# A kernel of feed-forward, attention and feed-forward on one Trainium2 core: float32 copies and GpSimd aggregation in the scan, and another order in the passage to attention

## The chip, the cores and the metric

One core of one Trainium2 chip. The metric is the device time of one execution in microseconds (us): 2141.98, the median of 3 runs (2139.95 to 2144.34).

## The reference, cut to what matters

`x` is 32 x 512 tokens of 256 channels (16384 rows), float32. There are 8 experts, and each takes the 2048 rows with its largest router probability.

```python
x = x + 0.5 * ffn(layernorm(x))       # the first feed-forward
x = x + attention(layernorm(x))       # causal, 512 x 512 per batch, one head of 256
x = x + 0.5 * ffn(layernorm(x))       # the second, same weights

def ffn(x):
    xn = x * rsqrt(mean(x * x) + eps) * norm_weight
    probs = softmax(xn @ router_w.T + router_b)
    gates, idx = top_k(probs.T, 2048)            # 2048 rows for each of 8 experts
    y = gelu(xn[idx] @ fc1.T + b1) @ fc2.T + b2  # 256 -> 1024 -> 256
    return scatter_add(y * gates) / scatter_add(gates)
```

## The kernel before, in words

The five engines each run their own program, written out by hand in order; semaphores join them. A *group* is 512 rows, four tiles of 128; there are 32 groups (NG). The stages are the scan, the routing and feed-forward of layer 0, attention, and the routing and feed-forward of layer 1.

**The scan** normalises every row (the two norms folded into one scale and one bias per row), stores the rows in `z_d` for the expert gathers, and computes the router logits. Groups go in pairs. SP loads 512 KB (L368, eight buffers `xin`) and stores each normalised group (L374). DVE takes statistics (`bn_stats` L937, waits for itself, `bn_aggr` L941). POOL turns mean and variance of a pair into scale and bias by a chain of five linked steps (`row_factors`, L516 to L522, a power at L519). ACT normalises four tiles into one of two buffers `zz` (L684), for which the store of two groups before must have landed, and then copies the group before, already transposed in PSUM, to float16 (`th`, two halves of 128 x 512, L658). DVE subtracts to get the low float16 half (`tl`, L948), four groups behind its statistics. PE transposes eight 128 x 128 float32 blocks per group (`tz`, L1403) and then, for the group before, runs 24 float16 products with 8 columns (`lg`, L1410: high x high, high x low, low x high). DVE adds the bias (L953). PE also multiplies weights here, and at L1381, L1385 and L1388 four or eight float32 products with 8 columns (router columns).

**The feed-forward** goes through 32 chunks of 512 chosen rows, the last four of them expert 7's. In turn m each engine does chunk m's first product (PE `fc1`, ACT gelu L764 and high half, DVE low half L1170) and chunk m-1's second (`fc2`, DVE bias add L1188, ACT scaled output `y_out`, POOL scatter-add L580 of four DMAs into `x1_d`). LAST is 32: turn 31 is the last with a first product, turn 32 has only the second product of chunk 31.

**The passage.** Attention's input is the finished `x1_d`. SP loads group g only when the scatters of chunk 28 + g and all earlier ones have landed (group 2 waits for chunk 30, group 3 for chunk 31) (`final_rows`, then `x_in`, L430); between these loads stand the four DMA transposes of each group's rows (`turned_rows`, L436). For each group: DVE statistics (`first_stats`), POOL `first_factors`, ACT `z_rows` (two halves, L729) and `z_high`, POOL `row_low` (L611), SP `turned_rows`. In the kernel before, `first_factors(0)` stands on POOL behind the scatter of chunk 29 in turn 30. In turn 31 POOL runs `weights` (four gathers), two scatters, `row_low(0)`, two scatters, `first_factors(1)`; in turn 32 two scatters, `row_low(1)`, two scatters, `first_factors(2)`. ACT puts `z_rows(z, 0)`, `z_rows(z, 1)` and `z_high(z)` into slots t = 0, 1, 2 of turns 31 and 32.

**Attention** runs turns c from EARLY = 3 with f = c-3 (PE `u_part`, `v_part`, `router_products`), a = c-4 (`scores`, exponentials, `pt` transposes of the probabilities, `values`), z = c-1 (rows being normalised) and r = c-5. ACT and DVE split u and v into halves (`hi_half`, `v_hi`, `lo_half`, `v_lo`). `u_part(0, m)` reuses the banks that `fc2` wrote, so it waits for the last bias adds. In turn 3 ACT runs `hi_half` twice, `z_rows(2)`, `v_hi(0, 0)`, `z_high(2)`, `v_hi(0, 1)`; the exponentials of turn 4 follow. DVE runs `first_stats(2)` behind `lo_half` in turn 3 and `first_stats(3)` ahead of `lo_half` in turn 4; ACT's `z_rows(3, 0)` stands between the two `hi_half` of turn 4.

Of the kernel before, what the change touches and what calls it, by code (L numbers as in the profile page):

```python
# [53 lines left out]
def macaron(nc, x, wq, wk, wv, wo, wo_t, norm_w, router_t, router_b, fc1_t, fc1_b, fc2_t, fc2_b, out):  # L54
    P = 128
# [45 lines left out]
    with ctx:  # L101
# [39 lines left out]
        rw_h = sb("rw_h", [P, KD, NE], F16)  # L141
        rw_l = sb("rw_l", [P, KD, NE], F16)
# [7 lines left out]
        nt = sb("nt", [P, 3, RING, TG], F32)  # L150
# [93 lines left out]
        zt_h = sb("zt_h", [P, 2, KD, S], F16, att)  # L244
        zt_l = sb("zt_l", [P, 2, KD, S], F16, att)
# [226 lines left out]
        def _(pool):  # L472
# [50 lines left out]

            def scan_turns(i):
                for w in range(WIDE // 2):
                    pool.wait_ge(s_mv, (WIDE // 2) * i + (w + 1))
                    wait(pool, s_z, WIDE * i + 2 * (w - 1))
                    row_factors(2 * w % RING, 2, 2 * w % RING).then_inc(s_scale, 1)
# [19 lines left out]
            def ffn_rows(layer, rows, acc):  # L548
# [44 lines left out]
                for m in range(2, LAST + 1):  # L593
# [4 lines left out]
                    if layer == 0 and m >= LAST - 1:  # L598
                        scatter(m - 1, 0, 2)
                        row_low(m - (LAST - 1))  # L600
                        scatter(m - 1, 2, TG)
                        first_factors(m - (LAST - 1) + 1)
# [3 lines left out]
                    if layer == 0 and m == LAST - 2:  # L606
                        first_factors(0)
# [46 lines left out]
        def _(act):  # L654
# [7 lines left out]
            for k in range(KD):  # L662
                steps.link(copy(rws[:, k, :], rw[:, k, :], scale=nws[:, k:k + 1]))
                steps.link(copy(rw_h[:, k, :], rws[:, k, :]))
# [10 lines left out]
            def th(g, u):  # L675
                for k in range(KD):
                    act.wait_ge(s_tp, KD * g + (k + 1))
                    if k == 0:
                        wait(act, s_lg, g - 1)
                    copy(zt_h[:, u, k, :], ps[u][:, k, :]).then_inc(s_th, 1)  # L680
# [6 lines left out]
            def scan_turns(i):  # L687
                for w in range(WIDE // 2):
                    act.wait_ge(s_scale, (WIDE // 2) * i + (w + 1))
                    for v in range(2):  # L690
# [4 lines left out]
                        if on(g - 1):  # L695
                            th(g - 1, (v - 1) % 2)
# [4 lines left out]
            th(NG - 1, (NG - 1) % 2)  # L701
# [43 lines left out]
            def ffn(layer):  # L745
# [51 lines left out]
                for m in range(LAST + 1):  # L797
                    n = N0 + m
                    ahead, c = n // NC + 1, n % NC
                    for t in range(TG):  # L800
# [12 lines left out]
                        if layer == 0 and m >= LAST - 1:  # L813
                            if t in (0, 1):
                                z_rows(m - (LAST - 1), t)
                            if t == 2:
                                z_high(m - (LAST - 1))
# [24 lines left out]
            def att_turn(c):  # L842
# [20 lines left out]
                if c == EARLY:  # L863
                    hi_half(s_u, f, u_h, s_uh, 1)
                if on(z):
# [8 lines left out]
                if on(f):  # L874
# [7 lines left out]
                if on(f):  # L882
# [13 lines left out]
        def _(dve):  # L896
# [13 lines left out]
            for k in range(KD):  # L910
                link(dve.tensor_tensor(rw_l[:, k, :], rws[:, k, :], rw_h[:, k, :], ALU.subtract))
# [33 lines left out]
            def tl(g, u):  # L945
                for k in range(KD):
                    dve.wait_ge(s_th, KD * g + (k + 1))
# [715 lines left out]
```

## Time and profile before

| | |
|---|---|
| median of 3 runs | 2141.98 us |
| profiled execution | 2142.5 us |
| its span, first to last instruction | 2140.8 us |
| mean granted clock of PE | 0.936 |
| PE / DVE / ACT / POOL busy | 1906.4 / 1399.0 / 1435.7 / 1213.2 us |

The profile is of one execution. Times in rows are microseconds from the start of the span, durations of groups nanoseconds where said. "Idle before" is time in which the engine waited, with what released it. PE is TensorE, DVE VectorE, ACT ScalarE, POOL GpSimd, SP the engine whose queue issues DMAs.

### The profile page before, as it was taken

The page shows a single profiled execution, that of the slowest core. Times are in us where ns is not written, and L with a number is a line of the kernel's source. Part 1 is how long each engine was busy: PE and PEld are TensorE (multiplying, and loading weights), DVE is VectorE, ACT ScalarE, POOL GpSimd, SP SyncE. Part 2 cuts the span into 40 slices and gives each one's busy share as a digit, 9 for nine tenths or more (in the row PEclk, how much of TensorE's full clock was granted, in tenths as well). Part 3 has the DMA queues.
Part 4 walks back from the last instruction along what each step waited for, and adds up shares of the span by engine and source line. Part 5 has one row for each costly group of instructions (what it writes and reads, how often), then busy time and mean ns, then how long its engine had stood idle before and what let it go on. Part 6 is the DMA issues. An engine that isn't in the chain of part 4 may idle for free. (4 is left out here: it accounts for less than half of the span.)

```text
span 2140.8 us, 40864 instructions
## 1 busy us (share of the span) xinstructions
PE 1906.4 (89%) x14740; PEld 1339.3 (63%) x14740; DVE 1399.0 (65%) x3900; ACT 1435.7 (67%) x2800; POOL 1213.2 (57%) x1366
## 2 busy tenths in 40 slices
PE   4742899999999999989999999318999999999997
PEld 3630566666666666667777777205666666666665
DVE  6978865555555554378888888688655555555542
ACT  6964666667666666478888887545676666666763
POOL 4302487676766767644444443114776767676765
PEclk8655999999999999999999999759999999999999
DMA  8885466565555545455555564213565646555543
GB/s 294 303 294 158 95 115 111 88 128 86 105 114 97 99 73 81 74 131 156 156 156 158 149 151 117 91 28 104 112 106 95 125 86 108 103 91 108 85 70 40
DMA packets 354059, 259.03 MB, mean 121 GB/s; under 512 B 229440, under 2 KB 333120, under 8 KB 353600
## 3 DMA queue, kind: packets, MB, share of 16 engines
q1 hardware_dynamic: 296512, 189.12, 32.8%
q0 software_dynamic: 57344, 67.29, 21.3%
q8 instruction: 117, 1.92, 0.4%
q14 instruction: 86, 0.70, 0.1%
HBM read 121.03 MB, written 101.71 MB: 104 GB/s over the span
## 5 line engine op out<-in xcount | busy, mean ns | idle before, releaser
L1170 DVE SCALAR_TENSOR_TENSOR hid_l<-hf,hid_h 128x512 f16<-128x512 f32 x512 | 355.6, 699 | 443.5 <-ACT hid_h L658 441.4
L1360 PE MATMUL ps<-w_h,hid_h 128*128 128x256 f16 x2048 | 559.8, 273 | 3.6 <-DVE hid_l L1170 3.6
L1361 PE MATMUL ps<-w_l,hid_h 128*128 128x256 f16 x2048 | 559.7, 273 | 0.0
L1362 PE MATMUL ps<-w_h,hid_l 128*128 128x256 f16 x2048 | 559.6, 273 | 0.0
L764 ACT ACTIVATE hf<-ps,b 128x512 f32<-128x512 f32 x512 | 346.6, 677 | 96.8 <-PE ps L1362 91.8
L1360 PE MATMUL ps<-xt,w_h 128*128 128x512 f16 x1024 | 391.5, 382 | 16.4 <-DMA xt<-xs 13.2
L560 POOL DMA_INDIRECT xe<-z_d,tok x256 | 270.3, 1056 | 230.5 <-DVE gate_at L1152 153.1
L1361 PE MATMUL ps<-xt,w_h 128*128 128x512 f16 x1024 | 391.2, 382 | 0.0
L1362 PE MATMUL ps<-xt,w_l 128*128 128x512 f16 x1024 | 391.0, 382 | 0.0
L658 ACT ACTIVATE ys<-yb,weight 128x256 f32<-128x256 f32 x256 | 128.0, 506 | 347.9 <-DVE yb L1188 335.7
L658 ACT ACTIVATE hid_h<-hf 128x512 f16<-128x512 f32 x512 | 322.4, 630 | 16.2
L570 POOL DMA_INDIRECT weight<-gate_d,gate_at x256 | 257.5, 1006 | 86.9 <-issue 77.4
L580 POOL DMA_INDIRECT out<-ys,tok x128 | 207.1, 1618 | 116.1 <-ACT ys L658 80.7
L580 POOL DMA_INDIRECT x_d<-ys,tok x128 | 209.3, 1635 | 111.4 <-ACT ys L658 78.9
L1360 PEld LDWEIGHTS ps<-w_h,hid_h 128*128 128x128 f16 x2048 | 200.9, 98 | 54.2 <-DVE hid_l L1170 3.8
L1361 PEld LDWEIGHTS ps<-w_l,hid_h 128*128 128x128 f16 x2048 | 200.8, 98 | 50.3 <-issue 0.3
L1362 PEld LDWEIGHTS ps<-w_h,hid_l 128*128 128x128 f16 x2048 | 200.8, 98 | 23.7
L1362 PEld LDWEIGHTS ps<-xt,w_l 128*128 128x128 f16 x1024 | 100.8, 98 | 122.9 <-issue 3.6
L1360 PEld LDWEIGHTS ps<-xt,w_h 128*128 128x128 f16 x1024 | 101.1, 99 | 112.9 <-DMA xt<-xs 13.8
L1188 DVE TENSOR_TENSOR yb<-ps,b_now 128x256 f32<-128x256 f32 x256 | 107.9, 422 | 92.3 <-PE ps L1362 92.1
L1361 PEld LDWEIGHTS ps<-xt,w_h 128*128 128x128 f16 x1024 | 100.8, 98 | 94.8 <-issue 2.8
L516 POOL TENSOR_TENSOR nt<-mv,minus_one 128x4 f32<-128x4 f32 (+1 forms) x80 | 17.2, 215 | 238.9 <-DVE mv L941 230.5
(279 smaller groups left out, 3715.2 us busy)
## 6 DMA issues: line engine op xcount, KB each, us to landing
w_st<-fc_t SPq DMA_DIRECT2D x32, 1024.0 KB, 5.8
xin<-x SPq DMA_DIRECT2D x32, 512.0 KB, 5.5
z_d<-zz SPq DMA_DIRECT2D x32, 512.0 KB, 3.8
xa<-x_d SPq DMA_DIRECT2D x32, 512.0 KB, 4.5
out<-x SPq DMA_DIRECT2D x32, 512.0 KB, 5.2
z_d<-z SPq DMA_DIRECT2D x32, 512.0 KB, 6.0
xe<-z_d,tok POOLq DMA_INDIRECT x256, 3.2
xt<-xs SPq DMA_TRANSPOSE x256
```

What stands on the lines that cost most here:

```text
L516: steps.done(pool.tensor_tensor(minus_m, m, minus_one[:, 0:n, :], ALU.mult))
L560: pool.indirect_dma_start(xe[:, n % 2, t, :], None, rows, bass.IndirectOffsetOnAxis(ap=tok[:, E % 3, k:k + 1].bitcast(U32), axis=0)).then_ ...
L570: pool.indirect_dma_start(weight[:, E % 3, k:k + 1], None, gate_d, bass.IndirectOffsetOnAxis(ap=gate_at[:, E % 3, k:k + 1].bitcast(U32), a ...
L580: pool.indirect_dma_start(acc, bass.IndirectOffsetOnAxis(ap=tok[:, E % 3, k:k + 1].bitcast(U32), axis=0), ys[:, n % 2, t, :], None, comput ...
L658: return act.activation(dst, src, ACT.Copy, **kw)
L764: act.activation(hf[:, f % HF, :], bank(FC1[f % 3]), ACT.Gelu, bias=b1[:, e, f:f + 1], scale=1.0 / WS).then_inc(s_gelu, 1)
L1170: dve.scalar_tensor_tensor(hid_l[:, n % 2, f, :], hf[:, f % HF, :], HS, hid_h[:, n % 2, f, :], ALU.mult, ALU.subtract).then_inc(s_hl, 1)
L1188: dve.tensor_tensor(yb[:, n % 2, t, :], bank(4 + t % 2)[:, 0:D], b2_now[:, n // NC % 2], ALU.add).then_inc(s_yb, 1)
L1360: pe.matmul(dst, lh, rh, start=first, stop=False)
L1361: pe.matmul(dst, lh, rl, start=False, stop=False)
L1362: return pe.matmul(dst, ll, rh, start=False, stop=last)
```

## The change

In the scan, ACT copies one half of the transposed group in float32 and DVE the other; the products are float32 with the unsplit weights, 8 per group; DVE runs `bn_stats` alone, without waiting for itself, and POOL combines the even and odd statistics of a pair of groups. The float16 splits of the router weights are dropped. In the passage, POOL runs `first_factors(0)` ahead of chunk 29's scatter, three scatters ahead of `row_low(0)`, and `first_factors(2)` ahead of the last two scatters; ACT's rows of group 0 move from slots 0, 1, 2 of turn 31 to slots 1, 2, 3, with an exponential of a constant after the last; ACT's `v_hi(0)` stands ahead of `z_rows(2)`; DVE's `first_stats(2)` stands in turn 32, slot 2, ahead of the last bias add; PE's `u_part(1)` stands ahead of `pt(0)`.

```diff
-        zt_h = sb("zt_h", [P, 2, KD, S], F16, att)
-        zt_l = sb("zt_l", [P, 2, KD, S], F16, att)
+        zt = sb("zt", [P, 2, KD, S], F32, att)
...
+            def pair_factors(at):
+
+                pair = slice(at, at + 2)
+                even, odd = ([bst[:, pair, :, first + k] for k in range(2)] for first in (1, 4))
+                total, apart_by, spread, square, part, c, half = (nt[:, k, pair, :] for k in range(7))
+                steps.done(pool.tensor_tensor(apart_by, even[0], odd[0], ALU.subtract))
+                steps.done(pool.tensor_tensor(spread, even[1], odd[1], ALU.add))
+                steps.done(pool.tensor_tensor(total, even[0], odd[0], ALU.add))
+                steps.sync()
+                steps.done(pool.tensor_tensor(square, apart_by, apart_by, ALU.mult))
+                steps.done(pool.tensor_scalar(part, spread, 4.0 / D, 4.0 * EPS * EPS / (1.0 + EPS), ALU.mult, ALU.add))
+                steps.done(pool.tensor_tensor(half, total, minus_half[:, :, :], ALU.mult))
+                steps.sync()
+                steps.link(pool.tensor_tensor(c, square, part, ALU.add))
+                steps.link(pool.tensor_scalar(c, c, (1.0 + EPS) / 4.0, 0.0, ALU.mult, ALU.add))
+                steps.link(pool.tensor_tensor(zs[:, pair, :], c, minus_half[:, :, :], ALU.pow))
+                return pool.tensor_tensor(zb[:, pair, :], half, zs[:, pair, :], ALU.mult)
+
             def scan_turns(i):
                 for w in range(WIDE // 2):
                     pool.wait_ge(s_mv, (WIDE // 2) * i + (w + 1))
                     wait(pool, s_z, WIDE * i + 2 * (w - 1))
-                    row_factors(2 * w % RING, 2, 2 * w % RING).then_inc(s_scale, 1)
+                    pair_factors(2 * w % RING).then_inc(s_scale, 1)
...
-                    if layer == 0 and m >= LAST - 1:
+                    if layer == 0 and m == LAST - 2:
+                        first_factors(0)
+                    if layer == 0 and m == LAST - 1:
+                        scatter(m - 1, 0, TG - 1)
+                        row_low(0)
+                        scatter(m - 1, TG - 1, TG)
+                        first_factors(1)
+                    elif layer == 0 and m == LAST:
                         scatter(m - 1, 0, 2)
-                        row_low(m - (LAST - 1))
+                        row_low(1)
+                        first_factors(2)
                         scatter(m - 1, 2, TG)
-                        first_factors(m - (LAST - 1) + 1)
                     else:
                         for n in scattered(m):
                             scatter(N0 + n)
-                    if layer == 0 and m == LAST - 2:
-                        first_factors(0)
...
-            def th(g, u):
-                for k in range(KD):
-                    act.wait_ge(s_tp, KD * g + (k + 1))
-                    if k == 0:
-                        wait(act, s_lg, g - 1)
-                    copy(zt_h[:, u, k, :], ps[u][:, k, :]).then_inc(s_th, 1)
+            def first_half(g, u):
+                act.wait_ge(s_tp, KD * g + 1)
+                wait(act, s_lg, g - 1)
+                copy(zt[:, u, 0, :], ps[u][:, 0, :]).then_inc(s_th, 1)
...
-                            th(g - 1, (v - 1) % 2)
+                            first_half(g - 1, (v - 1) % 2)
...
-                        if layer == 0 and m >= LAST - 1:
+                        if layer == 0 and m == LAST - 1:
+                            if t in (1, 2):
+                                z_rows(0, t - 1)
+                            if t == 3:
+                                z_high(0)
+                                act.activation(warm[:, :], ones[:, 0:1], ACT.Exp)
+                        if layer == 0 and m == LAST:
                             if t in (0, 1):
-                                z_rows(m - (LAST - 1), t)
+                                z_rows(1, t)
                             if t == 2:
-                                z_high(m - (LAST - 1))
+                                z_high(1)
...
                     hi_half(s_u, f, u_h, s_uh, 0)
                 if c == EARLY:
                     hi_half(s_u, f, u_h, s_uh, 1)
+                    v_hi(f, 0)
+                    v_hi(f, 1)
                 if on(z):
                     z_rows(z, 0)
                 if on(f) and c > EARLY:
@@ -871,7 +896,7 @@
                     pth(a, 3)
                 if on(z):
                     z_rows(z, 1)
-                if on(f):
+                if on(f) and c > EARLY:
                     v_hi(f, 0)
                 if on(z):
                     z_high(z)
@@ -879,7 +904,7 @@
                     act.wait_ge(s_scale2, r + 1)
                     wait(act, s_zst[r % 2], 16 * (NG // 2) + 16 * (r // 2))
                     rows(z2[:, r % 2], x2[:, r % 2], 2 + r % 2, WIDE + r % 2, (0, 1))
-                if on(f):
+                if on(f) and c > EARLY:
                     v_hi(f, 1)
                 if on(r):
                     rows(z2[:, r % 2], x2[:, r % 2], 2 + r % 2, WIDE + r % 2, (2, 3)).then_inc(s_z2, 1)
...
-            def tl(g, u):
-                for k in range(KD):
-                    dve.wait_ge(s_th, KD * g + (k + 1))
-                    dve.tensor_tensor(zt_l[:, u, k, :], ps[u][:, k, :], zt_h[:, u, k, :], ALU.subtract).then_inc(s_tl, 1)
+            def scan_stats(src, turn):
+                for t in range(TG):
+                    last = dve.bn_stats(bst[:, turn, t, :], src[:, t, 0:D])
+                return last
+
+            def second_half(g, u):
+                dve.wait_ge(s_tp, KD * (g + 1))
+                wait(dve, s_lg, g - 1)
+                dve.tensor_copy(zt[:, u, 1, :], ps[u][:, 1, :]).then_inc(s_tl, 1)
...
-                        last = stats(xin[:, 2 * w + v], (2 * w + v) % RING)
+                        last = scan_stats(xin[:, 2 * w + v], (2 * w + v) % RING)
                     last.then_inc(s_mv, 1)
                     for v in range(2):
                         if on(g + v - 6):
                             group_logits(g + v - 6, 6 + v)
                         if on(g + v - 4):
-                            tl(g + v - 4, v)
+                            second_half(g + v - 4, v)
...
+                        if layer == 0 and (m, t) == (LAST, 2):
+                            first_stats(2)
...
-                if c == EARLY:
-                    first_stats(EARLY - 1)
...
-            def logit_products(b, hi, lo):
+            def logit_products(b, columns):
                 for t in range(TG):
                     for k in range(KD):
-                        for n, (a, w) in enumerate(((hi, rw_h), (hi, rw_l), (lo, rw_h))):
-                            last = pe.matmul(bank(b)[:, t * NE:(t + 1) * NE], a[:, k, t * P:(t + 1) * P], w[:, k, :],
-                                             start=(k == 0 and n == 0), stop=(k == KD - 1 and n == 2))
+                        last = pe.matmul(bank(b)[:, t * NE:(t + 1) * NE], columns[:, k, t * P:(t + 1) * P], rws[:, k, :],
+                                         start=(k == 0), stop=(k == KD - 1))
...
-                transposes(ps[v], zz[:, v], s_tp, lambda k: wait(pe, s_tl, KD * (g - 2) + (k + 1)), in_runs)
+                transposes(ps[v], zz[:, v], s_tp, lambda k: wait(pe, (s_th, s_tl)[k], g - 1), in_runs)
 
             def lg(g, v):
-                pe.wait_ge(s_tl, KD * (g + 1))
+                pe.wait_ge(s_th, g + 1)
+                pe.wait_ge(s_tl, g + 1)
                 wait(pe, s_lge, g - 1)
-                logit_products(6 + v, zt_h[:, v], zt_l[:, v]).then_inc(s_lg, 1)
+                logit_products(6 + v, zt[:, v]).then_inc(s_lg, 1)
...
+                if c == EARLY + 1:
+                    u_part(f, 0)
+                    u_part(f, 1)
                 if on(a):
                     pt(a, 0)
                     pt(a, 1)
-                if on(f):
+                if on(f) and c != EARLY + 1:
```

## Rows read from the trace of the kernel before

**Rows 1.** Busy time while loads run: PE, PEld, DVE, ACT, POOL; PEclk, DMA share, GB/s

```profile
28.00:100.00 72.00, 51.58 (x675) 46.38 (x676) 62.81 (x230) 66.28 (x135) 25.26 (x54) 0.67 0.91 318
```

**Rows 2.** Timeline of SP's queue: stores of group 3, and of groups 24 to 31

```profile
29.50 0.33 SPq L374 DMA_DIRECT2D z_d<-zz  x1
...
98.84 24.25 SPq L374 DMA_DIRECT2D z_d<-zz  x8
```

**Rows 3.** DMA issues from 28 to 100 us: count, KB each, median us to landing

```profile
z_d<-zz SPq DMA_DIRECT2D x22, 512.0 KB, 4.0
```

**Rows 4.** Timeline of ACT: start, length; two groups in a row

```profile
106.98 2.07 ACT L684 ACTIVATE zz<-xin,zb,zs 128x256 f32<-128x256 f32 x4
...
109.90 2.08 ACT L684 ACTIVATE zz<-xin,zb,zs 128x256 f32<-128x256 f32 x4
```

**Rows 5.** Group of DVE's low halves, 0 to 140 us: busy, mean ns, idle before

```profile
L948 DVE TENSOR_TENSOR zt_l<-ps,zt_h 128x512 f16<-128x512 f32 x64 | 41.1, 682 | 14.0 <-ACT zt_h L658 14.0
```

**Rows 6.** Timeline of PE: warm transposes; first product, cold transposes; float32 router columns

```profile
40.41 1.09 PE L1403 MATMUL ps<-ident,zz 128*128 128x128 f32 x8 [0.36 <-ACT zz L684]
...
106.02 0.19 PE L1410 MATMUL ps<-rw_h,zt_h 128*128 128x8 f16 x1 [0.80 <-DVE zt_l L948]
...
106.68 1.95 PE L1403 MATMUL ps<-ident,zz 128*128 128x128 f32 x8
...
113.57 1.85 PE L1385 MATMUL ps<-r,wst 128*128 128x8 f32 x8
```

**Rows 7.** Busy time of two neighbouring stretches, columns as in rows 1

```profile
68.00:72.00 4.00, 4.00 (x62) 3.94 (x59) 3.85 (x14) 3.10 (x7) 1.12 (x2) 0.51 1.00 305
72.00:76.00 4.00, 2.42 (x43) 2.12 (x42) 3.85 (x14) 3.72 (x9) 2.40 (x5) 0.91 0.85 278
```

**Rows 8.** Timeline of POOL: first and last step of the first pair's factors

```profile
11.67 0.20 POOL L516 TENSOR_TENSOR nt<-mv,minus_one 128x8 f32<-128x8 f32 x1
...
14.15 0.20 POOL L522 TENSOR_TENSOR zb<-nt,zs 128x8 f32<-128x8 f32 x1
```

**Rows 9.** Timeline of PE in the passage: the matmuls after its three long waits

```profile
876.00 0.39 PE L1360 MATMUL ps<-xt,w_h 128*128 128x512 f16 x1 [1.41 <-ACT hf L764]
...
888.85 0.40 PE L1360 MATMUL ps<-w_h,hid_h 128*128 128x256 f16 x1 [3.56 <-DVE hid_l L1170]
...
916.71 1.15 PE L1553 MATMUL ps<-ident,pr 128*128 128x128 f32 x3 [4.87 <-ACT pr L850]
```

**Rows 10.** Timeline of ACT in the passage: two waits for POOL, one table load

```profile
874.28 1.09 ACT L729 ACTIVATE zz<-xa,zb,zs 128x256 f32<-128x256 f32 x2 [5.11 <-POOL zb L522]
...
910.83 2.07 ACT L729 ACTIVATE zz<-xa,zb,zs 128x256 f32<-128x256 f32 x4 [5.35 <-POOL zb L522]
...
914.90 1.28 ACT L850 ACT_TABLE_LOAD   x1
```

**Rows 11.** Timeline of POOL in the passage: first scatter of chunk 29, last of chunk 31

```profile
864.69 1.62 POOL L580 DMA_INDIRECT x_d<-ys,tok  x1 [8.01 <-ACT ys L658]
...
905.82 1.56 POOL L580 DMA_INDIRECT x_d<-ys,tok  x1 [0.30 <-issue]
```

**Rows 12.** Timeline of DVE in the passage: statistics 0, last two bias adds, statistics 3

```profile
864.79 0.38 DVE L941 BATCH_NORM_AGGREGATE mv<-bst 128x2 f32<-128x6 f32 x4
...
899.67 0.42 DVE L1188 TENSOR_TENSOR yb<-ps,b_now 128x256 f32<-128x256 f32 x1 [2.19 <-PE ps L1362]
902.29 0.42 DVE L1188 TENSOR_TENSOR yb<-ps,b_now 128x256 f32<-128x256 f32 x1 [2.19 <-PE ps L1362]
...
918.82 1.40 DVE L937 BATCH_NORM_STATS2 bst<-xa 128x6 f32<-128x256 f32 x4
```

**Rows 13.** Timeline of SP's queue in the passage: transposes 0, load 2, loads 3 to 5

```profile
887.68 6.34 SPq L436 DMA_TRANSPOSE zc<-zr  x4
894.44 0.36 SPq L430 DMA_DIRECT2D xa<-x_d  x1
...
912.48 1.47 SPq L430 DMA_DIRECT2D xa<-x_d  x3
```

More of the change, by code:

```diff
@@ L140, in macaron @@
         rws = sb("rws", [P, KD, NE], F32)
-        rw_h = sb("rw_h", [P, KD, NE], F16)
-        rw_l = sb("rw_l", [P, KD, NE], F16)
         g_h = sb("g_h", [P, KD, D], F16)
@@ L149, in macaron @@
         bst = sb("bst", [P, RING, TG, 6], F32)
-        nt = sb("nt", [P, 3, RING, TG], F32)
+        nt = sb("nt", [P, 7, RING, TG], F32)
         zs = sb("zs", [P, WIDE + 2, TG], F32)
@@ L663, in _ @@
                 steps.link(copy(rws[:, k, :], rw[:, k, :], scale=nws[:, k:k + 1]))
-                steps.link(copy(rw_h[:, k, :], rws[:, k, :]))
             copy(nbias[:, 0:1], nws[:, 0:1]).then_inc(s_split, 1)
@@ L700, in _ @@
                     attention_weights()
-            th(NG - 1, (NG - 1) % 2)
+            first_half(NG - 1, (NG - 1) % 2)
             stage_end(act, 1)
@@ L909, in _ @@
             link(dve.tensor_scalar(same_neg[:, :], same_one[:, :], -1.0, None, ALU.mult))
-            for k in range(KD):
-                link(dve.tensor_tensor(rw_l[:, k, :], rws[:, k, :], rw_h[:, k, :], ALU.subtract))
             def attention_weights():
@@ L942, in stats @@
                 return last
-            def tl(g, u):
-                for k in range(KD):
-                    dve.wait_ge(s_th, KD * g + (k + 1))
-                    dve.tensor_tensor(zt_l[:, u, k, :], ps[u][:, k, :], zt_h[:, u, k, :], ALU.subtract).then_inc(s_tl, 1)
+            def scan_stats(src, turn):
[6 more added lines that the diff above has]
+                dve.tensor_copy(zt[:, u, 1, :], ps[u][:, 1, :]).then_inc(s_tl, 1)
             def group_logits(g, b, earlier=0):
@@ L977, in _ @@
                 if g < NG + 4:
-                    tl(g - 4, g % 2)
+                    second_half(g - 4, g % 2)
             router_columns(3)
```

## The prediction, made before the changed kernel was run

> **What bounds the kernel now.** I first read the busy time by stretches. The change touches two places, the scan at the start (up to about 128 us) and the passage from the first feed-forward to attention (864 to 931 us); all else is untouched.
>
> In the scan, while inputs are still loading [rows 1], nothing is far from full: ACT 66.28 of 72 us, DVE 62.81, DMA share 0.91, and PE 51.58 at a mean granted clock of 0.67. The pace is read from SP's queue, which issues one store of normalised rows per group: from 29.50 to 98.84 us 21 groups pass [rows 2], 3.30 us each; the last eight issues, when no loads are left, span 24.25 us, so seven steps take 23.9, or 3.42 each. ACT alone needs 2.92 where nothing holds it [rows 4].
>
> In the passage I read PE's idle time, then backwards. PE waits 1.41, 3.56 and 4.87 us [rows 9]. ACT waits 5.11 us for a factor from POOL inside the last expert turn [rows 10]: the statistics were ready at 865.17 [rows 12], but POOL was issuing the four scatters of the turn before, from 864.69 [rows 11]. So the last hidden blocks come late, PE idles, and the second product then starts at the lower clock. The second wait of this kind, 5.35 us [rows 10], holds group 2's rows and, queued behind them on ACT, the halves of v and the first exponentials: that is PE's 4.87.
>
> **The change in the scan.** *ACT* loses one of two PSUM copies per group: 2.92 less half of the 0.85 us that two copies add to 2.07 [rows 4] is 2.5. *DVE* loses two subtractions of 682 ns [rows 5] and four aggregations, and gains one 128x512 copy from PSUM. The trace has no such DVE copy; from below nothing, from above the 682 ns of the subtraction that reads the same bank. I take 682, the nearest row. Either way DVE's need of 2.9 a group (62.81 over 21.8 groups) falls to about 2, and it stops being a limit.
>
> *POOL* gains the aggregation. Its chain for a pair of groups runs from 11.67 to 14.35 us, 2.7, with steps of 0.20 [rows 8]; six steps more are 1.2 at most, less what overlaps: I take 1.05, so 3.75. A pair takes over 6 us, so in the steady part ACT's work covers this; at ACT's own limit a pair would still last 5.0. At the very start nothing covers it, as POOL's constants end later than the first statistics: **+1.05**.
>
> *PE* loses 24 float16 products (0.66 us, from 106.02 to 106.68) and gains eight in float32 with eight columns. The nearest row has exactly that shape: eight take 1.85 us at the lower clock [rows 6]. Eight transposes take 1.95 there and 1.09 at the upper level. Without the tail of the last instruction of each, about 0.2 us (an estimate), a group costs PE 3.4 us at 1.2 GHz. At 2.4 GHz the products are bounded by 0.9 and 1.85; I take 1.0, as the transposes nearly halve, so 2.0 a group. Between these two lies the question, because the DMA needs 3.0: 3.30 times 0.91.
>
> What the clock does: in 68 to 72 us PE was busy 4.00 of 4 at 0.51, and the next stretch was granted 0.91 [rows 7]. With 3.4 us of work arriving every 3.1 us PE never idles at the lower level, so I expect the clock to rise, PE to catch up and idle, and the clock to fall again; the mean of 3.4 and 2.0 is 2.7, under the DMA's need. The Trainium skill (TensorE: Matmul & The Clock Gate, Part 4: PE-mode transpose) says that transposes do not engage the full clock as other matmuls do, which speaks against this change; the sum by it is that of the first rival. Eight transposes in 1.09 us at 40.41 [rows 6] show at least that they run at the upper level once it is granted.
>
> *What is late next* is the DMA. Normalised rows have two buffers, so two groups cannot pass faster than one normalise, the issue and a landing: 2.07 + 0.1 + 4.0 [rows 3, 4], 6.2 us, 3.1 a group. A DMA share of 0.97 gives 3.1 too. So 21 groups gain 0.20 each: **-4.2**. The ends are 0.30 a group (share 1.0: -6.3) and nothing.
>
> In the last seven steps no loads run. ACT would allow 2.5, PE 2.0 to 3.4 plus 1.85 for the router columns that sit there [rows 6]. I take 3.0 a group: **-2.9** (ends -6.4 and +2). The tail after the last group gains the long products (1.85 for 0.66) and loses a subtraction that waited for ACT's copy (0.68): about **+0.4**. The weight splits dropped before the scan count for nothing, since POOL's constants end later. The scan sums to +1.05 - 4.2 - 2.9 + 0.4 = **-5.6**.
>
> **The change in the passage.** First factors (0) now precede the four scatters, and ACT's rows of group 0 move one slot later. The factors take 2.9 us (2.7 and one step) from 865.2 on, so ACT finds them ready and both 1.41 and 3.56 go: the second product of the last turn can start at 883.9 (888.85 - 3.56 - 1.41) and takes four blocks of 2.62 (902.29 - 899.67, [rows 12]), to 894.4. That is almost 8 us early, and most of it is not kept. The four scatters go 3 us later; of the next four three precede the low half of rows 0, and its high half on ACT stands behind the last gelu. So SP's four transposes, which started at 887.68 and took 6.34 [rows 13], start near 889 and end near 894.5, and the load of group 2 queued behind them leaves no earlier than now (894.44). Statistics (2) now stand in DVE's queue ahead of the last bias add. The load lands after about 4 us, the statistics take 1.9 more, and the bias add, ready at 894.4, goes near 900.4. Queued behind it are ACT's last scaled output and the copies of u, and PE's second half of u: they come only 1 to 2 us earlier than now. PE idles 2 and 3 us here instead, and may lose its clock.
>
> The v halves ahead of group 2's rows, the Exp table load (1.28 us [rows 10], behind the last gelu, hidden by the second product) and u(1) ahead of the probabilities' transposes let the first exponentials start near 912 rather than 916, and PE works through its 4.87 of idle. But the turn's second half hangs on group 3: last scatter (905.82 [rows 11]), load (912.48 [rows 13]), statistics 3 (918.82 [rows 12]), factors, rows 3 on ACT, and u's second half queued behind those. First factors (2) now stand before the last two scatters and are fed by the statistics of 900.4, so the last scatter moves only to about 905.2, the load to 911, and statistics 3 to 916.2, where the moved probability copies are done as well. 918.82 - 916.2, rounded down: **-2.4**; ends -6 (the load of group 2 a full wait earlier) and +3 (that load late, below).
>
> **Sum.** -5.6 - 2.4 = -8.0. Against the profiled execution's 2142.5 us (span 2140.8 and 1.7 around it) that is 2134.5; the runs' median, 2142.0, lies 0.5 lower, so 2134.0. About 0.2%, 4.3 us, is what a measurement of this kernel can tell from no change.
>
> **The rivals.** *PE stays at the lower clock* (slower). Place: the transposes and the float32 products; price 3.5 us a group with a little waiting. It decides from the point where PE's need exceeds 3.30, the present pace. Then 21 x 0.20 = +4.2, the end 7 x 3.5 + 1.85 - 23.9 = +2.4, start and tail +1.4: +8, less 2.4, 2147.6. For it: the mean of 0.67 with PE busy 72% [rows 1]. Against: [rows 7], and that a full PE never pauses. Chance 0.13. The rule of the Trainium skill named above would make this the outcome; the trace agrees with it as far as that mean goes, not in 68 to 76 us.
>
> *The load of group 2 is late.* If it lands after about 902, the bias add queued behind its statistics comes later than now and every further microsecond is paid: at 4 us late the passage is +3, and with a weak scan (-2) the time is 2143. Chance 0.05.
>
> *The DMA gives little.* A share of 0.91 may be all that mixed loads and stores reach: pace 3.25 and then 3.3, +1.05 - 1.0 - 0.8 + 0.4 = -0.4, with the passage -2.8: 2139.2. For it: the share is 1.00 and 0.85 in neighbouring stretches [rows 7], so it is uneven rather than short of work. Chance 0.17.
>
> *More than I take.* Full DMA share (-6.3), the end at ACT's 2.5 (-6.4), start and tail +1.4, passage -5: -16, 2126. For it: the last groups have nothing else to wait for. Against: the router columns and the clock. Chance 0.15.
>
> **How the numbers follow.** My forecast has 0.50, its own range 2129 to 2138. Nearly all of it and the last rival are faster by more than 4.3: 0.65 together; the DMA rival and most of the late load give 0.20 for no change; the clock's rival and the rest of the late load 0.15 for slower. The range 2124 to 2145 takes in the ends of the DMA and the passage and leaves out most of the slower rival and the far end of the best.
>
> **What would show it.** Right: stores paced at about 3.1 us with a DMA share near 0.97; the granted clock swinging; DVE and ACT idle in the scan; no ACT wait on POOL near 869; the second product over by 895; then DVE waiting for the load of group 2 ahead of the last bias add. Wrong: PE without idle at clock 0.5 through the scan (the first rival), ACT waiting for POOL's factors in the steady scan, or the first full attention turn more than 6 us earlier, counted from the end of the routing.

## The result, and the profile after

The changed kernel takes 2197.59 us (median of 8 runs, 2193.85 to 2200.86) against 2141.70 for the kernel before (8 runs beside it): ratio 1.0251, interval 1.0235 to 1.0267. I forecast 2134.0. The time lies outside the range and far beyond the rival on the slower side.

Where it went is best seen by stretches that end at the same event in every kernel. The scan ends when SP can issue the first weight load (`w_st`); the routing and feed-forward end at the load of group 0 for attention; the passage ends at DVE's first maximum of attention's turn 5. All are read from the timeline.

| kernel (one profile each) | scan | to the load of group 0 | passage | rest of the span |
|---|---|---|---|---|
| before | 128.58 | 725.93 | 77.12 | 1209.17 |
| after | 185.94 | 723.74 | 75.75 | 1212.27 |

So the scan lost 57.4 us and the passage gained 1.4. The second and fourth stretch are not touched by the change; over all profiles of this study they move between 723.5 and 727.9 and between 1208.0 and 1214.6, and this jitter is why a few microseconds are read here from the stretch, not from the whole.

SP's timeline of the kernel after, which answers to [rows 2] (start, duration, instruction; the fused line is the last eight stores):

```profile
36.35 0.33 SPq L371 DMA_DIRECT2D z_d<-zz  x1
45.15 0.33 SPq L371 DMA_DIRECT2D z_d<-zz  x1
...
61.09 0.33 SPq L371 DMA_DIRECT2D z_d<-zz  x1
...
116.19 0.33 SPq L371 DMA_DIRECT2D z_d<-zz  x1
...
132.13 37.07 SPq L371 DMA_DIRECT2D z_d<-zz  x8
169.25 0.61 SPq L380 DMA_DIRECT2D x_d<-x  x1
185.94 0.39 SPq L391 DMA_DIRECT2D w_st<-fc_t  x1
```

From 61.09 to 116.19 eleven groups pass, 5.01 us each, where it was 3.30. By stretches of the windows view (columns: PE, PEld, DVE, ACT, POOL busy with instructions, granted clock, DMA share, GB/s), to be held against [rows 1]:

```profile
40.00:60.00 20.00, 20.00 (x120) 19.68 (x119) 9.17 (x25) 13.03 (x28) 6.10 (x21) 0.68 0.68 232
60.00:80.00 20.00, 20.00 (x97) 20.00 (x97) 9.89 (x28) 10.63 (x21) 5.60 (x18) 0.50 0.61 209
100.00:120.00 20.00, 20.00 (x98) 20.00 (x97) 7.01 (x22) 9.78 (x19) 4.65 (x12) 0.50 0.62 209
140.00:160.00 20.00, 20.00 (x96) 20.00 (x97) 5.89 (x16) 10.09 (x19) 5.44 (x14) 0.50 0.25 105
```

ACT and DVE are idle for about half of the time or more, and the DMA share is 0.6 while loads run: PE alone is full, at the lower clock, for over 120 us. What fills it, by groups of PE's instructions up to 200 us and in its timeline (whose last row ends with the window, inside a group's sixteen records):

```profile
L1437 PE MATMUL ps<-rws,zt 128*128 128x8 f32 x512 | 106.5, 346 | 0.0
L1431 PE MATMUL ps<-ident,zz 128*128 128x128 f32 x256 | 60.3, 415 | 19.2 <-ACT zz L701 19.2
```
```profile
42.83 1.82 PE L1437 MATMUL ps<-rws,zt 128*128 128x8 f32 x15
44.50 1.07 PE L1431 MATMUL ps<-ident,zz 128*128 128x128 f32 x8
45.41 1.85 PE L1437 MATMUL ps<-rws,zt 128*128 128x8 f32 x16
47.12 1.76 PE L1431 MATMUL ps<-ident,zz 128*128 128x128 f32 x8
48.67 3.42 PE L1437 MATMUL ps<-rws,zt 128*128 128x8 f32 x16
51.95 1.95 PE L1431 MATMUL ps<-ident,zz 128*128 128x128 f32 x8
53.69 1.50 PE L1437 MATMUL ps<-rws,zt 128*128 128x8 f32 x7
```

Two things are to be seen. The code issues eight products for each of 32 groups, 256 in all; the trace has 512. A float32 product that is no transpose stands there as two records, sixteen a group, while the 256 transposes are 256 records. And at 47 us the clock falls with PE busy without a pause: sixteen records go from 1.85 to 3.42 us. From there a group is 53.69 - 48.67 = 5.02 us of PE, which is the pace of the stores.

### The profile page after: what moved, and what is told of

Same layout as the page of the kernel before. It is cut to its first block and busy times, and to the rows that moved or that the text cites. A ratio compares the mean times of both kernels' runs of the same rounds, so it can differ in the third digit from the quotient of the medians.

```text
span 2197.7 us, 40237 instructions
## 1 busy us (share of the span) xinstructions
PE 1990.0 (91%) x14484; PEld 1429.7 (65%) x14484; DVE 1370.4 (62%) x3738; ACT 1423.7 (65%) x2767; POOL 1229.8 (56%) x1446
## 5 line engine op out<-in xcount | busy, mean ns | idle before, releaser
L1388 PE MATMUL ps<-w_h,hid_h 128*128 128x256 f16 x2048 | 558.3, 273 | 0.0
L1388 PE MATMUL ps<-xt,w_h 128*128 128x512 f16 x1024 | 391.7, 383 | 16.4 <-DMA xt<-xs 14.5
L1388 PEld LDWEIGHTS ps<-w_h,hid_h 128*128 128x128 f16 x2048 | 200.3, 98 | 50.0 <-DVE hid_l L1198 0.3
L1388 PEld LDWEIGHTS ps<-xt,w_h 128*128 128x128 f16 x1024 | 101.1, 99 | 112.7 <-DMA xt<-xs 15.1
L1194 DVE TENSOR_TENSOR xs<-xe,xs 128x256 f16<-128x256 f32 x256 | 92.0, 419 | 63.1 <-ACT xs L678 63.1
```

Source lines behind the costliest of these rows:

```text
L1194: dve.tensor_tensor(xs[:, t, 1, :], xe[:, n % 2, t, :], xs[:, t, 0, :], ALU.subtract).then_inc(s_xsl, 1)
L1388: pe.matmul(dst, lh, rh, start=first, stop=False)
```

## The experiments

Theory: the loss is PE's, made of two terms, the doubled price of the float32 products and a clock that a full PE does not get back; the passage works as predicted but is blocked. Rivals: another loop sets the pace of 5.0 (copies, POOL's longer chain); the passage is part of the loss; the clock or the price alone is the cause. "Before" beside each run was timed on the same chip.

**Half of the products.**
```diff
                 for t in range(TG):
-                    for k in range(KD):
-                        last = pe.matmul(bank(b)[:, t * NE:(t + 1) * NE], columns[:, k, t * P:(t + 1) * P], rws[:, k, :],
-                                         start=(k == 0), stop=(k == KD - 1))
+                    last = pe.matmul(bank(b)[:, t * NE:(t + 1) * NE], columns[:, t % KD, t * P:(t + 1) * P], rws[:, t % KD, :],
+                                     start=True, stop=True)
```


> The changed kernel with four float32 products per group instead of eight: each tile uses one half of the channels, so the logits are of half the sum. Theory (TensorE's price of the float32 products sets the pace): records per group fall from 24 to 16, at 0.208 us each at the lower clock 3.3 us, so stores pace at 3.3 to 3.5 us instead of 5.0, and the time falls by 32 x 1.5 to 1.65, to 2145 to 2150. Rival (the loop through the copies on ACT and DVE, or POOL's chain, sets the pace): pace and time stay within 10 us of 2197.6.

2151.78 us (one run) beside 2145.02 for before. Here and in the next run the logits choose other rows, so the scan is what counts; the stretches behind it, 724.15 and 725.30, lie within the jitter above. The windows view:
```profile
60.00:80.00 20.00, 20.00 (x98) 20.00 (x97) 13.82 (x40) 16.45 (x33) 10.67 (x34) 0.50 0.94 331
80.00:100.00 20.00, 20.00 (x99) 20.00 (x98) 12.53 (x37) 15.97 (x31) 9.63 (x28) 0.50 0.94 322
```
Stores from 52.62 to 100.66 us: 15 groups, 3.20 each; scan 135.69. Eight records less a group brought 1.8 us: the price is confirmed, and the rival loops are out, as copies and POOL's chain are unchanged here. This kernel has just the load that I had priced, eight records a group, and PE, full for 60 us, still stays at 0.50.

**Two products of 16 columns.** The same place:
```diff
-                for t in range(TG):
-                    for k in range(KD):
...
+                for t in (0, 2):
+                    last = pe.matmul(bank(b)[:, t * NE:(t + 2) * NE], columns[:, t // 2, t * P:(t + 1) * P], rws[:, :, :],
+                                     start=True, stop=True)
```

> The changed kernel with two float32 products of 16 columns per group: the logits of half of the rows are left out and the rest are of half the sum. Theory (TensorE's price): 12 records per group, 2.5 us at the lower clock, under the 3.0 that the transfers need; so the transfers set a pace of 3.1 (time 2134, the sum of my prediction), and nothing but the products stood in its way. Rival (the DMA gives little): pace 3.25 to 3.3 and 2138 to 2142. Rival (not TensorE): pace stays near 5.0.

2138.79 (one run) beside 2145.02; scan 122.23, 6.35 under before. Stores from 52.28 to 98.86: 15 groups, 3.11 each; the last eight take 19.39. With PE out of the way (15.56 and 15.91 of 20 us busy in 60 to 100) the rest of the change gives what it was to give. The clock behaves otherwise here, too. PE's timeline:
```profile
105.12 1.97 PE L1431 MATMUL ps<-ident,zz 128*128 128x128 f32 x8
106.89 0.88 PE L1436 MATMUL ps<-rws,zt 128*128 128x16 f32 x4
107.60 1.79 PE L1431 MATMUL ps<-ident,zz 128*128 128x128 f32 x8
109.23 0.52 PE L1436 MATMUL ps<-rws,zt 128*128 128x16 f32 x4
```
With nothing but transposes and these products behind it, the granted clock goes up at 109 us (0.50 from 104 to 108, 0.86 from 108 to 112), as it does near 82 and 119 us. It is down again by 87 and by 113 us, each time behind a pause of over 1 us.

**Two wide products more.** The changed kernel with, ahead of each group's products,
```diff
+                for _ in range(2):
+                    pe.matmul(bank(6 + v)[:, 32:512], wide_ones[:, 0:P], wide_ones[:, 0:480], start=True, stop=True)
```


> The changed kernel with two float16 products of 480 columns more per group, ahead of the float32 ones; nobody reads what they give. Theory (the clock that stays at 0.50 is half of the loss, and other matrix work brings it back): granted clock near 1.00 in the scan, 24 records at 0.114 us and two of 0.2 are 3.1 us a group, the pace is 3.2 to 3.4, and the time falls to 2138 to 2146 although TensorE has more to do. Rival (nothing in this loop raises the clock): two more of 0.4 us a group at the lower level, pace 5.8, time 2218 to 2228.

2146.09 (one run) beside 2145.02: 1.1 us over before, where the changed kernel lies 55.9 over it. Windows and PE's timeline:
```profile
60.00:80.00 20.00, 20.00 (x174) 19.10 (x173) 14.29 (x42) 16.23 (x32) 11.35 (x37) 1.00 0.95 342
```
```profile
35.89 3.70 PE L1402 MATMUL ps<-wst 128*128 128x256 f32 x16
...
101.18 1.09 PE L1433 MATMUL ps<-ident,zz 128*128 128x128 f32 x8 [0.89 <-ACT zz L702]
...
104.22 1.07 PE L1433 MATMUL ps<-ident,zz 128*128 128x128 f32 x8
105.13 0.57 PE L1455 MATMUL ps<-wide_ones 128*128 128x480 f16 x2
105.53 1.85 PE L1439 MATMUL ps<-rws,zt 128*128 128x8 f32 x16
107.23 1.07 PE L1433 MATMUL ps<-ident,zz 128*128 128x128 f32 x8
```
PE is as full as before, does more, and does it at the upper level. But a group is 107.23 - 104.22 = 3.01 us of PE, 2.6 without the wide products, where I took 2.0. Scan 130.19, 1.6 over before: repairing the clock in this way, at 0.40 us a group for the wide products, gives back nearly all of the loss, and no gain.

**One wide product**, with the passage unblocked as below.
```diff
-                for _ in range(2):
+                for _ in range(1):
```

> The changed kernel with one more float16 product of 480 columns per group instead of two, and the passage as in the run beside it. Theory (one is enough to hold the clock, and with the clock up TensorE still sets the pace where no loads are left): granted clock near 1.00 from 60 to 110 us, 2.8 us a group after the last load instead of 3.0, scan 1.5 to 2 us shorter than with two; with the passage's 2 to 3 the time is 3 to 4 us under the run with two, ratio to before 0.998 to 0.9995. Rival (one is not enough): clock 0.50, 5.4 us a group, 60 to 70 us slower than before.

The rival: 2207.15, ratio 1.0300 (1.0287 to 1.0313).
```profile
52.00:56.00 4.00, 4.00 (x38) 3.96 (x36) 3.92 (x11) 3.39 (x7) 2.24 (x5) 1.00 0.87 285
56.00:60.00 4.00, 4.00 (x32) 3.98 (x32) 2.56 (x9) 2.65 (x6) 2.84 (x8) 0.84 0.99 396
60.00:64.00 4.00, 4.00 (x21) 3.87 (x20) 1.80 (x6) 4.00 (x9) 1.47 (x8) 0.50 0.89 298
```
The upper level lasts some 12 us longer than in the changed kernel and is then lost, and the pace is 5.4. My theory that one is enough was wrong.

**Two wide products in groups 0 to 15 only**, passage unblocked.
```diff
-                for _ in range(2):
+                for _ in range(2 if g < 16 else 0):
```

> The changed kernel with the two float16 products of 480 columns in groups 0 to 15 only; passage with the last bias add unblocked. Theory (the clock follows what TensorE runs at the time; transposes and float32 products of 8 columns alone do not keep it, however busy it is): near 1.00 while the wide products are there, 0.50 within a few microseconds of the last one (at about 70 us), with TensorE busy without a pause on both sides; the stores then pace at 5.0 us, and the time is 2143 to 2148 plus 15 groups x 1.8, 2168 to 2175. Rival (once up, an unbroken stream keeps it up): clock 1.00 to the end of the scan, 2.6 us a group after the last load, 2136 to 2142.

2176.52 (one run) beside 2144.98. PE's timeline at the end of the wide products:
```profile
79.56 0.57 PE L1455 MATMUL ps<-wide_ones 128*128 128x480 f16 x2
79.96 1.85 PE L1439 MATMUL ps<-rws,zt 128*128 128x8 f32 x16
82.46 1.09 PE L1433 MATMUL ps<-ident,zz 128*128 128x128 f32 x8 [0.65 <-ACT zz L702]
83.39 1.88 PE L1439 MATMUL ps<-rws,zt 128*128 128x8 f32 x16
85.11 1.95 PE L1433 MATMUL ps<-ident,zz 128*128 128x128 f32 x8
86.86 3.42 PE L1439 MATMUL ps<-rws,zt 128*128 128x8 f32 x16
```
The last wide product is at 79.6 us, later than I put it, as group 15 comes later; by 85 everything lasts twice as long. The clock went with the wide products, after one pause of 0.65 us. The pause alone does not explain it: in the run with two wide products in every group PE paused 0.89 us at 101 us, and the level stayed.

**The passage alone**, on the scan of before.

> The passage of the change alone, on the scan of before. Theory (the prediction's second half): the second product of the last turn ends about 8 us earlier, most of it is given back ahead of the last bias add, and the time is 1.4 to 2.4 us under the kernel before, ratio 0.9989 to 0.9993; DVE waits some 6 us for the load of group 2 ahead of the last bias add. Rival (load of group 2 late): 0 to 3 us slower. Other rival (the passage is itself part of the loss): over 5 us slower.

2144.58 beside 2145.02, ratio 0.9995 (0.9984 to 1.0005): the time cannot tell it from nothing. The passage can: 75.89 us against 77.12, and 75.6 to 76.0 in the three kernels above that carry it unaltered. DVE's timeline:
```profile
892.22 0.42 DVE L1201 TENSOR_TENSOR yb<-ps,b_now 128x256 f32<-128x256 f32 x1 [2.20 <-PE ps L1375]
898.99 1.41 DVE L950 BATCH_NORM_STATS2 bst<-xa 128x6 f32<-128x256 f32 x4 [6.35 <-DMA xa<-x_d]
...
901.10 0.42 DVE L1201 TENSOR_TENSOR yb<-ps,b_now 128x256 f32<-128x256 f32 x1 [0.18 <-issue]
...
915.16 1.40 DVE L950 BATCH_NORM_STATS2 bst<-xa 128x6 f32<-128x256 f32 x4
```

**The passage unblocked**, on the scan of before.
```diff
                         row_low(1)
-                        first_factors(2)
                         scatter(m - 1, 2, TG)
+                        first_factors(2)
...
-                        if layer == 0 and (m, t) == (LAST, 2):
+                        if layer == 0 and (m, t) == (LAST, 3):
                             first_stats(2)
```


> The passage of the change on the scan of before, with two of its moves altered: the statistics of group 2 stand behind the last bias add instead of ahead of it, and POOL's factors of group 2 behind the last two scatters, as before the change. Theory (what blocks the passage's gain is the last bias add queued behind the load of group 2, as the prediction has it): no 6.35 us wait ahead of the last bias add, the last scatter at about 902 instead of 906.3, the load of group 3 at about 907.5 instead of 910.25, its statistics at 912.4 instead of 915.2, and the time 2 to 3 us under the passage as changed, 3 to 4.5 under the kernel before (ratio 0.998 to 0.9986). Rival (the factors of group 2 come 3 us later and take that back): within 1 us of the passage as changed, ratio 0.9992 to 1.000.

2141.47 beside 2144.64, ratio 0.9987 (0.9977 to 0.9996); passage 73.58. DVE again:
```profile
893.43 0.42 DVE L1201 TENSOR_TENSOR yb<-ps,b_now 128x256 f32<-128x256 f32 x1 [2.20 <-PE ps L1375]
897.61 1.41 DVE L950 BATCH_NORM_STATS2 bst<-xa 128x6 f32<-128x256 f32 x4 [3.75 <-DMA xa<-x_d]
...
912.58 1.40 DVE L950 BATCH_NORM_STATS2 bst<-xa 128x6 f32<-128x256 f32 x4
```
Counted from the load of group 0 (854.90 and 853.48 in these two profiles) the last bias add comes 6.2 us sooner, the last scatter 4.5, the load of group 3 3.8; its statistics, behind other work on DVE, 1.2. The passage gains 2.3 more: these 1.2, and 1.1 behind those statistics, where products run less long at the lower clock (granted 0.73 and 1.00 in 69 to 72 and 72 to 75 us from the load of group 0, for 0.50 and 0.67). So the block is shown, and its price is small.

**Wide products and the unblocked passage together.**

> The changed kernel with two float16 products of 480 columns in every group and the passage with the last bias add unblocked: all of the change but the clock and the block. Theory: scan 1 to 2 us longer than before (as in the run with two and the passage as changed), passage 3.5 us shorter, so 1 to 3 us under the kernel before, ratio 0.9985 to 0.9997. Rival (the passage's gain is not additive): ratio 1.000 to 1.001.

2153.56 beside 2144.98, ratio 1.0047 (1.0030 to 1.0064): slower, against my theory. The granted clock was 1.00 from 60 to 120 us, but the scan took 133.86 (in the profile, of the fastest of the four runs, 2149.31): with the loads over, a group is still 2.9 us, and from the copy behind the last store to the weight load PE's backlog takes 10.96 us where it was 5.45. The passage was 75.97; in this profile the four transposes of group 0's rows took 6.52 us instead of 5.17, and ACT waited 2.27 us for them. With four times to one, this run says more of two wide products than the one above: also at the full clock the changed scan loses, as long as it carries the wide products. Without them a group would be some 2.6 us of PE (3.01 less 0.40, an estimate), under the 3.1 of the transfers; no run here holds the clock up without them.

**The aggregation on GpSimd alone**: float16 products and copies of before, `pair_factors` of the change on POOL, passage unblocked; and the same kernel once more.
```diff
-                        last = stats(xin[:, 2 * w + v], (2 * w + v) % RING)
+                        last = scan_stats(xin[:, 2 * w + v], (2 * w + v) % RING)
...
-                    row_factors(2 * w % RING, 2, 2 * w % RING).then_inc(s_scale, 1)
+                    pair_factors(2 * w % RING).then_inc(s_scale, 1)
```

> The float16 products and copies of before, but the statistics combined on GpSimd as in the change; passage as in the first run of this call. Theory (ACT sets the pace of the scan of before: in 40 to 100 us it waits only 3.5 of 60 us, so freeing DVE gives nothing there, and POOL's longer chain costs about 1 us at the start): 0 to 1.5 us slower than the first run of this call. Rival (DVE's statistics are part of the pace): 3 to 6 us faster than it.

> The run with the aggregation alone once more, as the neighbour of the run before it on the same chip. Both theories: 73.4 us from the load of group 0 to the scores of turn 5, ratio 0.997 to 0.999.

Ratio 0.9978 (0.9968 to 0.9988), then 0.9973 (0.9963 to 0.9983). Against the run without it the median is 2.4 us less, but the scans are 127.20 and 128.83 against 127.34, and the intervals overlap: neither theory is shown; if there is an effect, it is too small to place. Only the start is plain: the first store leaves at 17.80 and 17.81, where it left at 16.48.

**ACT's order in turn 4**, on the kernel just named.
```diff
-                if on(z):
+                if on(z) and c != EARLY + 1:
                     z_rows(z, 0)
...
                     pth(a, 3)
+                if on(z) and c == EARLY + 1:
+                    z_rows(z, 0)
```


> As the run with the aggregation alone (float16 products, unblocked passage), but in attention's turn 4 ACT's first rows of group 3 stand behind the second half of u and the last two copies of the probabilities instead of ahead of them. Theory (the rest of the passage's gain is lost where these copies queue behind rows that wait 3.5 us for POOL's factor of group 3: TensorE then idles 3.9 us ahead of its last values and works the next 4 us at the lower clock): that idle falls under 1 us, the clock stays near 1.00 from 920 to 928, and from the load of group 0 to the scores of turn 5 it is 69.5 to 71.5 us instead of 73.4; time 2 to 4 us less, ratio 0.996 to 0.997. Rival (group 3's rows, now 1 to 2 us later, take it back): the stretch stays within 1 us of 73.4.

2130.28 beside 2139.10 for its neighbour and 2143.84 for before: ratio 0.9940 (0.9923 to 0.9957). The passage is 68.02 us against 73.45, and turn 6 follows after 12.68 instead of 13.77. The windows of the neighbour, then of this kernel, both from about 62 to 70 us after the load of group 0 (853.97 and 849.86):
```profile
916.00:920.00 4.00, 0.98 (x9) 0.63 (x7) 1.08 (x4) 2.75 (x6) 1.05 (x3) 1.00 0.63 164
920.00:924.00 4.00, 3.12 (x18) 2.32 (x19) 3.85 (x11) 2.09 (x4) 1.84 (x1) 0.69 0.00 2
```
```profile
912.00:916.00 4.00, 4.00 (x58) 3.60 (x57) 2.48 (x7) 3.46 (x7) 0.95 (x1) 1.00 0.62 166
916.00:920.00 4.00, 4.00 (x34) 2.61 (x31) 3.75 (x17) 1.45 (x6) 3.10 (x7) 1.00 0.23 46
```
The rows still wait for POOL (1.91 us), but the copies no longer stand behind them. This is the fastest kernel of the study, and it beats both. Not all of the 5.43 us is the order's: the first maximum of turn 4, ahead of the altered place, already comes 50.78 us after the load of group 0 instead of 52.45. The granted clock there, 45 to 51 us after that load, was 1.00 in this profile and 0.85, then 0.59 in the neighbour's; why was not traced. That leaves 3.76 us behind it, and 1.09 in turn 6.

All stretches, one profile each:

| kernel | scan | passage |
|---|---|---|
| half of the products | 135.69 | 75.61 |
| two products | 122.23 | 75.77 |
| two wide | 130.19 | 76.00 |
| one wide, unblocked | 188.04 | 73.59 |
| two wide to group 15, unblocked | 163.96 | 73.69 |
| two wide, unblocked | 133.86 | 75.97 |
| passage alone | 128.46 | 75.89 |
| unblocked alone | 127.34 | 73.58 |
| aggregation, and again | 127.20, 128.83 | 73.44, 73.45 |
| ACT's order | 126.35 | 68.02 |

## Why the prediction was wrong

**The price of the float32 products: the first step that failed.** I took [rows 6], "eight take 1.85 us", for eight products. The row L1385 x8 counts records, and the code there issues four (two halves by two). The term was 1.85 us a group at the lower clock and is 3.4; PE's need was 3.4 and is 5.0. The count was to be had from the kernel before: x16 on L1372 belongs to eight products, too. (The "four or eight" float32 products of L1381, L1385 and L1388 in the words on the kernel before are records as well: two and four products.) The Trainium skill (FP8 and Floating Point Precision, TensorE Precision Notes) says that true float32 takes four passes through the array. The trace agrees on wide ones: 16 records of 256 columns took 3.53 us at the upper level (35.89 to 39.42 above), 0.44 for each of the eight products, and four passes of 256 columns at 2.4 GHz are 0.43 (an estimate from that page).

**The clock: the second.** I argued from [rows 7] that a PE that never idles is granted the upper level. It was not: 20.00 of 20 us busy at 0.50, for over 120 us here and for 60 us with half of the products. In the changed kernel eight transposes went from 1.97 us to 1.04 across the 256-column weight products (36 to 42 us), and back 5 us after them. In [rows 7] a full stretch at 0.51 did come before one at 0.91, but with other work in it. Groups of PE's instructions from 68 to 72 us of the kernel before, two of four:
```profile
L1403 PE MATMUL ps<-ident,zz 128*128 128x128 f32 x14 | 3.3, 409 | 0.0
L1410 PE MATMUL ps<-rw_h,zt_h 128*128 128x8 f16 x16 | 1.5, 172 | 3.1 <-DVE zt_l L948 3.1
```
Between the transposes stood float16 products, just those that the change takes out; the row said nothing of float32 ones. The Trainium skill (TensorE: Matmul & The Clock Gate, Why this matters for your kernels) asks for a TensorE kept busy to get the full clock; here the measurement differs. The Trainium skill (TensorE: Matmul & The Clock Gate, Part 4: PE-mode transpose), in the rule that the prediction weighed and set aside, says that transposes do not count as busy in the same way; the fall in the stream of transposes and small float32 products agrees with it, but the rise at 109 us in the run with two products, where transposes are 1.77 of the 2.48 us from 105.12 on, does not follow from it. The same eight transposes a group stand in all of these streams. What the changed kernel has besides is its long row of float32 products with eight columns; that these failed to hold the clock is argued, not shown, as no run has them without the transposes.

**Together.** With my price and the low clock (half of the products) the loss is 6.8 us, close to the +5.6 of the first rival; with the true price and the clock up the scan is 1.6 to 5.3 us longer, the wide products' own 0.40 us a group included; with both, 57.4. The terms are not to be added: the pace is the larger of PE's need and the 3.1 of the transfers, and only both together put PE at 5.0. The rival had the right mechanism with the wrong price, so its time was far off.

**The other terms of the scan held.** Start +1.05: the first store came 1.32 later (17.81 for 16.49). The DVE copy, taken as 682 ns, is 691. The pace of 3.1 with the DMA as the bound is 3.11 with PE out of the way, at a DMA share of 0.92 to 0.95 where I took 0.97, and the whole scan then gains 6.35 where the sum said 5.6; the last steps gained more than I took, since PE was not in them.

**The passage.** -2.4 was forecast, -1.4 measured. Its steps came as told: no ACT wait on POOL ahead of the second product, that product over early, DVE's 6.35 us wait ahead of the last bias add, statistics 3 some 3 us sooner. What the term left out is what comes behind statistics 3: from them to the end of the passage 14.51 us pass, where it was 12.81. The later gain queues on ACT behind rows that wait 3.55 us for POOL's factor of group 3, PE idles 3.92 us, and its next products run at the lower level; in the kernel before these two waits are 2.07 and 1.20 us, and the stretch at the lower level lies earlier, behind PE's 4.87 (windows view, the passage alone, then before):
```profile
924.00:928.00 4.00, 4.00 (x20) 2.86 (x19) 2.73 (x11) 0.45 (x2) 3.39 (x5) 0.50 0.06 12
```
```profile
916.00:920.00 4.00, 3.29 (x9) 1.51 (x10) 3.78 (x14) 2.88 (x11) 0.53 (x1) 0.50 0.98 296
...
924.00:928.00 4.00, 2.80 (x27) 2.24 (x26) 3.20 (x8) 3.96 (x8) 0.00 (x0) 1.00 0.26 91
```
I had named the loss of the clock for the idle ahead, not here. The run with ACT's order altered shows it: with the copies no longer behind that wait PE stays at 1.00, and 3.76 us go behind turn 4's first maximum.

## What to carry to other kernels

Before a row's duration becomes a price, divide its count by the number of instructions in the code: records, not calls, were counted here. A full engine is not an engine at full speed; read the granted clock of the very stretch, and ask of each exchange of products whether it also changes what holds the clock. And of a reordering ask which queued work stands behind the next late thing: the passage gave 1.4 us with two such blocks in it, and 9.1 without, 1.7 of these from a clock that happened to stay up ahead of the second.

## What the runs showed of the hardware

More work made the kernel over 50 us faster: two float16 products of 480 columns a group, whose result nobody reads, kept the granted clock at 1.00, and one did not. From 20 to 36 us the profile's clock column shows 1.00 in the changed kernel, but eight transposes last 1.97 us there (31.30) as at the lower level; at the start of a run the column is to be checked against a duration. The four DMA transposes of group 0's rows took 5.2 us in most profiles and 6.3 to 6.5 in three (before among them); why was not traced.
